# Local attention: the output bias added by TensorE in the output sum instead of by GpSimd in the chunk

**Trace summary.** One profiled execution on the slowest core, in us unless ns is written; L12 is line 12 of the kernel. 1 busy time (PEld: TensorE's weight loads), 2 busy tenths in 40 slices (PEclk: granted clock), 3 DMA queues, 4 the chain that ended last, 5 costly groups with the idle time before them and its releaser, 6 DMA issues.

```text
span 862.5 us, 17030 instructions
## 1 busy us (share of the span) xinstructions
PE 665.2 (77%) x5854; PEld 493.6 (57%) x5854; DVE 562.2 (65%) x1222; ACT 441.9 (51%) x605; POOL 441.2 (51%) x548
## 2 busy tenths in 40 slices
PE   2978989886738999995799999882365049999990
PEld 0534444445638999994355555551354049999990
DVE  4778778674745666665589888655663026666667
ACT  1544667664625777773422332006654027777784
POOL 4951448757261666662333333324577724666630
PEclk9999999998978999997899999996568569999996
DMA  6920000001032333325000000000031122333246
GB/s 197 276 23 0 1 13 25 26 26 47 16 99 57 91 89 91 93 61 156 25 25 1 1 1 0 1 1 1 23 102 54 49 70 58 91 94 92 78 119 203
DMA packets 69215, 53.33 MB, mean 62 GB/s; under 512 B 8656, under 2 KB 62672, under 8 KB 68880
## 3 DMA queue, kind: packets, MB, share of 16 engines
q1 hardware_dynamic: 54064, 29.95, 14.3%
q0 software_dynamic: 9088, 18.70, 6.5%
q10 hardware_dynamic: 5984, 3.61, 1.4%
HBM read 29.47 MB, written 24.87 MB: 63 GB/s over the span
## 4 chain that ended last, share of the span: by engine, by line
PE 56%; DVE 16%; POOL 12%; ACT 7%; issue 6%; DMA 3%; SPq 0%; POOLq 0%; DVEq 0%; ACTq 0%
PE psum L1898 16%; PE psum L1880 12%; POOL xg L188 9%; PE psum L739 6%; PE psum L1082 3%; PE psum L723 3%; PE psum L1073 3%; PE psum L1884 3%; PE psum L1124 2%; DVE X L111 2%; PE psum L1863 2%; ACT xf L256 2%; DVE win_mix L1022 2%; ACT win_xn L912 1%; DVE amax_net L1279 1%
## 5 line engine op out<-in xcount | busy, mean ns | idle before, releaser
L1691 POOL DMA_INDIRECT yt<-ffn_ys,ffn_xg x156 | 149.3, 957 | 118.9 <-DVE ffn_ys L1831 95.1
L1699 ACT ACTIVATE psum<-psum,scal 128x1024 f32<-128x1024 f32 x110 | 119.6, 1088 | 143.4 <-PE psum L1884 84.3
L1898 PE MATMUL psum<-W,ffn_hh 128*128 (+1 forms) x1760 | 170.5, 223 | 1.9 <-DVE ffn_hl L1817 1.9
L1898 PE MATMUL psum<-W,ffn_hl 128*128 (+1 forms) x880 | 162.4, 222 | 0.0
L1817 DVE SCALAR_TENSOR_TENSOR ffn_hl<-psum,scal,ffn_hh 128x1024 f16<-128x1024 f32 x110 | 141.2, 1284 | 27.0 <-ACT ffn_hh L1705 21.1
L188 POOL DMA_INDIRECT xg<-xs,slots x128 | 126.3, 987 | 62.1 <-issue 32.8
L1898 PEld LDWEIGHTS psum<-W,ffn_hh 128*128 128x128 f16 x1760 | 147.7, 100 | 7.7 <-DVE ffn_hl L1817 2.3
L1705 ACT ACTIVATE ffn_hh<-psum,scal 128x1024 f16<-128x1024 f32 x110 | 122.6, 1114 | 3.6
L1880 PE MATMUL psum<-ffn_xT,W 128*128 128x256 f16 x936 | 115.2, 273 | 0.1
L1880 PEld LDWEIGHTS psum<-ffn_xT,W 128*128 x936 | 86.1, 98 | 11.4 <-issue 0.9
L1898 PEld LDWEIGHTS psum<-W,ffn_hl 128*128 128x128 f16 x880 | 87.7, 100 | 0.0
(11 more groups left out here) (214 smaller groups left out, 1113.3 us busy)
## 6 DMA issues: line engine op xcount, KB each, us to landing
ffn_xg<-xg SPq DMA_DIRECT2D x78, 129.0 KB, 2.2
rows<-yt SPq DMA_DIRECT2D x32, 256.0 KB, 4.7
staged_w<-in_exp_w SPq DMA_DIRECT2D x16, 256.0 KB, 5.2
yt<-ffn_ys,ffn_xg POOLq DMA_INDIRECT x156
xg<-filler SPq DMA_DIRECT2D x16, 129.0 KB
X<-in_x SPq DMA_DIRECT2D x8, 256.0 KB, 4.4
xg<-xs,slots POOLq DMA_INDIRECT x128, 2.4
out<-X ACTq DMA_DIRECT2D x8, 256.0 KB, 4.4
```

Of the source, the lines that this page charges most:

```text
L1691: pool.indirect_dma_start(out=yt_d, out_offset=bass.IndirectOffsetOnAxis(ap=xg[:, k % LOADS, t, 2 * D:].bitcast(u32), axis=0), in_=ys[:, k ...
L1699: act.activation(psH[i % 2][:], psH[i % 2][:], ACT.Silu, scale=scal[:, 3:4]).then_inc(silued, 1)
L1898: last = pe.matmul(psY[i % 2][:, t * D:(t + 1) * D], h[:, i % RING, rows], w, start=(c == 0 and k == 0), stop=(c == FC - 1 and k == 2))
```

**Timings so far.**

| what | value |
|---|---|
| median of 3 runs | 864.72 us (864.35 to 865.15) |
| the profiled execution, its own time | 864.62 us |
| its span in the trace | 862.5 us |
| busy in the span: PE, PEld | 665.2 us, 493.6 us |
| busy in the span: DVE, ACT, POOL | 562.2 us, 441.9 us, 441.2 us |
| steps of the window stage, by the turn L1064 | 488.42, 508.61, 528.79 us |
| last add_output (L1027) of the stage | at 582.57 us |
| pair of L1082 on the chain, at 543.73 us | 0.86 us |
| three L994 of VectorE on the chain, at 548.57 us, the POOL engine quiet | 1.88 us |

**Task.**

```python
def _L0_attn_b_ref(hidden_states, w_q, b_q, w_k, b_k, w_v, b_v, w_o, b_o):   # 16 heads of 8, window of 7
    q = hidden_states @ w_q + b_q            # k and v likewise
    ...
    k_win = k[:, :, idx_c, :]
    v_win = v[:, :, idx_c, :]
    scores = jnp.einsum('bhsd,bhskd->bhsk', q, k_win) * SCALE
    scores = jnp.where(valid[None, None], scores, -jnp.inf)
    attn = jax.nn.softmax(scores, axis=-1)
    out = jnp.einsum('bhsk,bhskd->bhsd', attn, v_win)
    out = out.transpose(0, 2, 1, 3).reshape(b, s, h)
    return out @ w_o + b_o

x = x + _L0_attn_b_ref(_layernorm(x, axis=-1), ...)
```

**Change tried.** GpSimd's addition of bo to the chunk and its semaphore are left out. Before the first reduce of each chunk, TensorE multiplies one row of 128 ones (the first row of the tile ones32, which is filled in the preparation) with one row of bo, once per tile of tokens: four fp32 matmuls with a contraction over one partition, 128 output rows and 128 columns. They open the sum in the PSUM bank.

```diff
-        biased = Signal(sem("biased"), 1)
+        ones32 = consts["ones32"]
...
                 if has(n, 2):
                     last_products(n + 2)
-
-                pool.tensor_tensor(chunk(n).rearrange("p (t d) -> p t d", t=T), chunk(n).rearrange("p (t d) -> p t d", t=T),
-                                   bo[:].unsqueeze(1).to_broadcast([P, T, D]), ALU.add).then_inc(biased.sem, 1)
...
             def add_output(n):
                 dve.wait_ge(reduced.sem, reduced.at(n, 1))
-                dve.wait_ge(biased.sem, biased.at(n, 1))
                 dve.tensor_tensor(chunk(n), psO[:], chunk(n), ALU.add).then_inc(layer_done.sem, 1)
...
                     part = 2 * k if k < 2 else k + 2
+                    if k == 0:
+                        for t in range(T):
+                            pe.matmul(psO[:, t * D:(t + 1) * D], ones32[0:1, :], bo[0:1, :], start=(t == 0), stop=False,
+                                      skip_group_check=True)
                     for t in range(T):
                         last = pe.matmul(psO[:, t * D:(t + 1) * D], mix[:, part, t * P:(t + 1) * P], wo[:],
-                                         start=(k == 0 and t == 0), stop=(k == 4), skip_group_check=True)
+                                         start=False, stop=(k == 4), skip_group_check=True)
```

**After the run.** Change in run time: +0.8%.

| what | before | changed |
|---|---|---|
| median | 864.93 us (864.35 to 865.52, 4 runs) | 871.97 us (870.51 to 873.58, 4 runs) |
| ratio, changed to before | | 1.008 (95%: 1.0062 to 1.0098) |
| the profiled execution, its own time | 864.62 us | 873.58 us |
| its span | 862.5 us | 871.8 us |

The kernel became 7.0 us slower, where 2.6 us were forecast. The bias matmuls are L1121.

What follows compares the result with a forecast made beforehand. The prediction took the window stage's chain of waits as the bound: chunks 0 to 4 add nothing, chunks 5 to 7 add 3 x 0.89 = 2.7 us to 864.72 us. It predicted 867.3 us, 8 times in 10 between 865.5 and 868.7.

Steps and rivals of the forecast that it cites:

- Five chunks absorb the bias: Window stage, chunks 0 to 4: TensorE's 1.54 us idle before the turn absorbs the bias matmuls; nothing gained or lost.
- some 0.7 us back: Chunks 0 to 4: without GpSimd's addition VectorE recovers about 0.7 us, paying for a later start of its last weighting.
- GpSimd's part is worth nothing: GpSimd's addition of bo: not waited for in chunks 0 to 4, and its saving buys nothing at the end.
- The last three chunks pay: Chunks 5, 6 and 7: no such idle time, so each bias adds 0.89 us to the chain, 2.7 us in sum.
- a rival: Tail: denser TensorE work moves the clock dip off the chain, some 1.6 us back, 865.8 us; no separate chance given.

**Why the prediction failed.**

**The main cause.** The one-row bias matmuls keep TensorE at its low clock in the last chunk, which costs 4.3 us, and each group of four costs 1.28 us where 0.89 us were forecast. In the changed kernel's profile TensorE was granted 0.50 (1.2 GHz) from 577.0 to 590.6 us, 13.6 us, where the kernel before had 3.4 us. With the same four matmuls in a form with all 128 rows (the identity times the bias, which stands in every partition) the low stretch was 3.4 us again and the time 865.38 us, against 871.37 us with one row on the same chip and 865.46 us for the kernel before.

**Five chunks absorb the bias: right.** The prediction said that in the chunks that still have a norm to wait for, TensorE's idle time takes up the added work. It fell from 1.54 to 0.27 us, and the steps stayed at 20.2 us. The prediction gave VectorE some 0.7 us back once GpSimd's addition was gone. It was more: with the addition alone left out, VectorE's three products fell from 3.60 to 2.54 us, and in the changed kernel to 1.89 us, as they start later there and miss GpSimd's own products too. Nothing waited for that. GpSimd's addition had taken 1.72 us beside these products, and 1.27 us where none ran:

```profile
546.83 1.27 POOL L891 TENSOR_TENSOR X<-X,bo 128x512 f32<-128x512 f32 x1
```

The Trainium skill, "SBUF — State Buffer", section "Who interferes with whom", says that a VectorE instruction with two SBUF inputs contends with a GpSimd instruction that reads SBUF. By that rule both had to be slow together and fast alone, and the traces agree, with 3.60 against 1.89 us and 1.72 against 1.27 us.

**GpSimd's part is worth nothing: right.** Without its addition, and with nothing in its place, the kernel took 864.63 us, ratio 0.9987 (0.9972 to 1.0002).

**The last three chunks pay: right in place, wrong in size.** The prediction took 0.89 us for the bias of each of the last three chunks, from a reduce with the same number of columns, and argued only about the columns (three times 0.89 us on 864.72 us is 867.4 us; it named 867.3). That term was mis-sized: it is 1.28 us. VectorE's wait behind it in chunk 5 grew by 1.28 us, from 1.02 to 2.30. In the form with all rows bias and reduce cost 0.89 us each; in the one-row form 1.08 and 1.09. The rest, 0.39 us, is lost at the two changes between one row and 128 rows: between them the last six of the eight one-row records take 0.83 us together and the last of them 0.27 us, so they follow each other every 0.11 us, as with all rows. The timelines of chunk 5 show the first change. One row first, then all rows:

```profile
548.40 0.38 PE L1107 MATMUL psum<-win_probsT,head_copy 112*128 112x512 f16 x1
...
548.71 0.96 PEld L1121 LDWEIGHTS psum<-bo,ones 1*128 1x128 f32 x8 [0.42 <-issue]
548.71 1.15 PE L1121 MATMUL psum<-bo,ones 1*128 1x128 f32 x8
```

```profile
545.02 0.38 PE L1107 MATMUL psum<-win_probsT,head_copy 112*128 112x512 f16 x1
545.02 1.08 PEld L1121 LDWEIGHTS psum<-bo,ident 128*128 128x128 f32 x8
545.23 1.05 PE L1121 MATMUL psum<-bo,ident 128*128 128x128 f32 x8
```

With all rows the weight load starts together with the matmul ahead of it and is hidden behind it. With one row it starts 0.31 us after that matmul's start, with 0.42 us of idle time before it. The Trainium skill, "TensorEngine Tiling (Array Packing)", section "Key Properties", says that changing the tiling mode drains TensorE. The 0.39 us per chunk agree with a drain on either side, if one row is run in such a mode, which the trace doesn't name.

**The clock: the step that was missing.** The prediction's sum put the clock at nothing; it stood only in a rival, that denser TensorE work takes chunk 6's low stretch off the chain and gives some 1.6 us back. That did happen, in the changed kernel (a pair of matmuls fell from 1.65 to 0.86 us, and the chunk gave back 1.69 us) and in the form with all rows, but not where GpSimd's addition was left out and TensorE got no work. The same question was not asked of the last chunk. From its turn of the probabilities to its end it took 582.57 - 571.09 = 11.48 us before and 592.78 - 575.72 = 17.06 us after, 5.58 us more, of which 1.28 us are the bias at full clock and 4.3 us the longer time at the low clock. The rows add up to that: 0.62 us in front of the bias (7.16 against 6.54 us), 1.83 us in the bias and the reduce behind it (2.00 us each instead of 1.08 and 1.09), and 1.84 us from there to the add_output (5.89 against 4.05 us).

**The sum by what was measured.** 3 x 1.28 = 3.84 us for three biases, less 1.69 us for chunk 6, plus 4.3 us for the low clock: 6.45 us. The traces show 6.46 us from the turn of the last chunk's xn to the last add_output (53.78 to 60.24 us). The measured loss is 7.0 us in one comparison and 5.9 us in the other. For all rows the same sum is 2.67 - 1.69 = 0.98 us; the trace shows 0.99 us, and the times none (865.38 against 865.46 us, ratio 0.999 to 1.0022), which is within their noise.

**Form or place.** The one-row form also delays the last chunk's pause, in which TensorE waits for the softmax, and the clock might have stayed low for that alone. It was tested. All rows with two extra matmuls, so that the pause ended 43.30 us after the turn of xn as against 43.18, showed full clock through the whole last chunk and 865.95 us. One row in all chunks but the last, with the pause at 43.18 us, showed a low stretch of 6.8 us and 867.58 us. The times are the firmer half of this: 13 executions with one row in every chunk took 870.5 to 874.0 us, and the ten of each of the other forms 863.2 to 867.6 us (all rows), 865.3 to 868.3 us (all rows, late) and 863.7 to 868.8 us (one row except in the last chunk). So the form decides on the long stretch. That the others had 3.4, 0 and 6.8 us was read in one execution each, and what sets these lengths is open.

What is not settled either is how one row does it. In the changed kernel the clock was low from 577.0 us on, before the last chunk's bias ran at 582.88, and stayed low for some 5.7 us behind it, from 584.89 to 590.6 us. The form with all rows also has other values in its operand, the identity instead of a row of ones, and no run separates these values from the number of rows. TensorE was busy for 2.82 of 3.00 us in the first of the low stretches and for all of the next three. The Trainium skill, "TensorE: Matmul & The Clock Gate", section "What's actually happening", says that the clock follows how busy TensorE has been recently. Busy time as the profile counts it doesn't explain these stretches, for it was full or nearly full in them. Nor is all of it local: kernels with one-row bias matmuls had more low clock in their profiles than the others even where no bias matmul has run yet (granted clock 0.72 against 0.86 between 72 and 84 us), with the same instructions there. What is shown is that the loss comes and goes with the form of these matmuls.

**What to carry to other kernels.**

In this kernel a group of matmuls with a contraction of one row wasn't priced by its columns alone: the change of shape on both sides cost 0.39 us more, and the clock came back late after a short pause of TensorE. Where the operand stands in all partitions anyway, a full-row form (identity times a broadcast tile) gives the same sum, and here it did so without the loss; it gained nothing over GpSimd's addition either. Before TensorE work is added, read the granted clock of every stretch behind it, not only of the one where a dip is seen.

**What the runs showed of the hardware that was not expected.**

- Four one-row fp32 matmuls amid matmuls of 112 or 128 rows cost 1.28 us, with what the reduce behind them lost; the same four with 128 rows cost 0.89 us.
- With TensorE busy 2.82 to 3.00 of every 3.00 us, the granted clock stayed at 0.50 for 13.6 us.
- The gated attention runs long before the first bias matmul (at 447.7 us in the changed kernel) and is the same in all kernels. Between 72 and 84 us the granted clock was 0.72 in each of the four profiles of kernels with one-row bias matmuls and 0.86 in each of the four others; between 150 and 175 us it was 0.86 against 0.93. On the chain of waits, the four took 368.3 to 368.6 us from the attention's turn near 60 us (L690) to the norm near 426 us (L909 in the changed kernel), the others 365.5 to 366.0 us. Why is open; it was not tested. How much of it the times hold is open too: from one row to all rows they differ by 6.0 us, of which the tail has 60.26 - 54.77 = 5.5 us.
